# Weighed sums of a state-space layer kept in two halves, each begun by ScalarE and joined by TensorE

### What does this kernel compute?

```python
dt = softplus(einsum('bld,ed->ble', z, dt_w) + dt_b)
BC = einsum('bld,nd->bln', z, x_proj_w)
Bm, Cm = BC[..., :16], BC[..., 16:]
dA = exp(dt[..., None] * A)
dBz = (dt * z)[..., None] * Bm[:, :, None, :]
h = scan(dA, dBz)                       # h[l] = dA[l] * h[l-1] + dBz[l]
y = einsum('bldn,bln->bld', h, Cm) + z * Dp
```

### What does the change do?

The 16 states are split into two halves of 8 (`HALF`). Each half has its own sum in `acc`, and ScalarE writes the first product of each (states 0 and 8) where VectorE added state 8 before. TensorE turns the four token tiles of the first half into the same place of `pY` in slots 3, 3, 4 and 5 (`half_turn`), and the second half in slots 4 to 7 as before. To make room for the larger `acc`, `Bt` has no memory of its own: it lies in the first 32 partitions of `hT`, and the copy into `hT` waits for the store of the `Bt` before.

```diff
--- before.py
+++ after.py
@@ -714,7 +714,9 @@
 CT = CH // P
 CHUNKS = T // CH
 UNITS = N * EB
-WEIGHED = UNITS - CT
+HALF = N // 2
+FIRST = 2 * CT
+WEIGHED = UNITS - FIRST
 F_LAST = F - (FB - 1) * P
 
 TURN_LAG, SUM_LAG, KEEP_LAG = 5, 7, 1
@@ -727,7 +729,7 @@
     "z": (21, 25, 29, 33), "residual": 25, "B": (33, 34), "B_copy": 37, "C": 39, "C_copy": 41,
     "dt": (36, 38, 41, 43, 45, 47, 49, 51), "dt_exp": (41, 46, 50, 54), "dt_log": (42, 47, 51, 55),
     "dt_ln": (44, 49, 53, 57), "dt_low": (44, 49, 53, 57), "dt_sum": (45, 50, 54, 58), "dtz": (46, 51, 55, 59),
-    "skip": (1, 2), "sum_turn": (4, 5, 6, 7), "ssm": (9, 10, 11, 11), "out": (12, 13, 14, 15),
+    "skip": (1, 2), "half_turn": (3, 3, 4, 5), "sum_turn": (4, 5, 6, 7), "ssm": (9, 10, 11, 11), "out": (12, 13, 14, 15),
     "back_squares": (16, 18), "xa": (16, 18), "base": (17, 19), "back_mean": 19, "back_rms": 20, "back_row": 21, "back_turn": 22,
     "hnT": 24, "ffn_gate_product": (25, 29, 35, 40, 44, 48), "ffn_up_product": (27, 31, 37, 42, 46, 50),
     "ffn_exp": (27, 31, 37, 42, 46, 50), "ffn_ln": (27, 31, 37, 42, 46, 50),
@@ -781,9 +783,9 @@
         dt = sb("dt", [P, 2, EB, CH])
         dtz = sb("dtz", [P, 2, EB, CH])
         C = sb("C", [P, 2, CT, N])
-        Bt = sb("Bt", [2 * N, CH])
+        Bt = hT[0:2 * N, 0, :]
         Bn = sb("Bn", [P, 2, CH])
-        acc = sb("acc", [P, CT, DI])
+        acc = sb("acc", [P, 2, CT, DI])
         xa = sb("xa", [P, CT, D])
         hnT = sb("hnT", [P, DC, CH])
         ff = sb("ff", [P, FB, CH])
@@ -895,10 +897,11 @@
 
             before = v // UNITS
             v %= UNITS
-            if v < CT:
-                wait(eng, s_first, (c + before) * CT + v + 1)
+            half, at = v // (HALF * EB), v % (HALF * EB)
+            if at < CT:
+                wait(eng, s_first, (c + before) * FIRST + half * CT + at + 1)
             else:
-                wait(eng, s_acc, (c + before) * WEIGHED + v - CT + 1)
+                wait(eng, s_acc, (c + before) * WEIGHED + v - (half + 1) * CT + 1)
 
         def chunks(eng, slots):
 
@@ -1078,6 +1081,7 @@
                         act.wait_ge(s_fullF[d], c * F_USES[d] + 1)
 
                         wait(act, s_fullF[0], c * F_USES[0])
+                        wait(act, s_bt, 16 * c)
                         a.activation(hT[:, d, :], pF[d][:, :], ACT.Copy, scale=w["norm1"][:, d:d + 1]).then_inc(s_hT, 1)
                 for b in range(EB):
                     n = c * EB + b
@@ -1167,13 +1171,15 @@
                 wait(act, s_scan, U - A_BANKS + 1)
                 a.activation(dA[u % A_BANKS][:, :], dt[:, q, k, :], ACT.Exp, scale=negA[:, k * N + n:k * N + n + 1]).then_inc(s_dA, 1)
 
-            def weigh_first(v, c, q):
-
+            def weigh_first(half, t, c, q):
+
+                v = half * HALF * EB + t
                 act.wait_ge(s_ht, c * UNITS + v + 1)
                 act.wait_ge(s_C, c + 1)
                 if not isinstance(c, int) or c > 0:
-                    act.wait_ge(s_yT, (c - 1) * CT + v + 1)
-                a.activation(acc[:, v, :], pH[v % HT_BANKS][:, :], ACT.Copy, scale=C[:, q, v, 0:1]).then_inc(s_first, 1)
+                    act.wait_ge(s_yT, (c - 1) * CT + t + 1)
+                a.activation(acc[:, half, t, :], pH[v % HT_BANKS][:, :], ACT.Copy,
+                             scale=C[:, q, t, half * HALF:half * HALF + 1]).then_inc(s_first, 1)
 
             def keep_state(u, c):
 
@@ -1188,8 +1194,9 @@
                     kept = u - KEEP_LAG
                     if kept % EB == EB - 1 and (kept >= 0 or has_back):
                         keep_state(kept, c)
-                    if 0 <= u - SUM_LAG < CT:
-                        weigh_first(u - SUM_LAG, c, q)
+                    for half in range(2):
+                        if 0 <= u - SUM_LAG - half * HALF * EB < CT:
+                            weigh_first(half, u - SUM_LAG - half * HALF * EB, c, q)
                     if has_front:
                         front(u, c + 1, 1 - q)
                     if has_back:
@@ -1280,11 +1287,16 @@
                     for b in (0, 1):
                         t_.matmul(pY[b][:, :], skip[:, b, :], z[:, q, b, :], start=True, stop=False)
                 for t in range(CT):
+                    if u == AT["half_turn"][t]:
+
+                        pe.wait_ge(s_acc, WEIGHED * c + WEIGHED // 2)
+                        for b in range(EB):
+                            t_.matmul(pY[b][:, t * P:(t + 1) * P], acc[:, 0, t, b * P:(b + 1) * P], ident, start=False, stop=False)
                     if u == AT["sum_turn"][t]:
 
                         pe.wait_ge(s_acc, WEIGHED * (c + 1) - CT + t + 1)
                         for b in range(EB):
-                            last = t_.matmul(pY[b][:, t * P:(t + 1) * P], acc[:, t, b * P:(b + 1) * P], ident, start=False, stop=(t == CT - 1))
+                            last = t_.matmul(pY[b][:, t * P:(t + 1) * P], acc[:, 1, t, b * P:(b + 1) * P], ident, start=False, stop=(t == CT - 1))
                         last.then_inc(s_yT, 1)
                 for t in range(CT):
                     if u == AT["out"][t]:
@@ -1428,11 +1440,11 @@
             def weigh(v, c, q):
 
                 n, t, q, V = of(c, q, v)
-                if n == 0:
+                if n % HALF == 0:
                     return
                 dve.wait_ge(s_ht, V + 1)
                 taken(dve, v - CT, c)
-                v_.scalar_tensor_tensor(acc[:, t, :], pH[v % HT_BANKS][:, :], C[:, q, t, n:n + 1], acc[:, t, :],
+                v_.scalar_tensor_tensor(acc[:, n // HALF, t, :], pH[v % HT_BANKS][:, :], C[:, q, t, n:n + 1], acc[:, n // HALF, t, :],
                                         op0=ALU.mult, op1=ALU.add).then_inc(s_acc, 1)
 
             def slots(c, q, has_front, has_back):
```

### What did one profiled run look like?

One profiled execution on the slowest core, in us unless ns is written; L12 is line 12 of the kernel. 1 busy time (PEld: TensorE's weight loads), 2 busy tenths in 40 slices (PEclk: granted clock), 3 DMA queues, 4 the chain that ended last, 5 costly groups with the idle time before them and its releaser, 6 DMA issues. The chain is left out here.

```text
span 2499.5 us, 31915 instructions
## 1 busy us (share of the span) xinstructions
PE 2221.2 (89%) x8668; PEld 1345.7 (54%) x8669; DVE 1427.2 (57%) x2086; ACT 952.5 (38%) x1747; POOL 1308.6 (52%) x1094
## 2 busy tenths in 40 slices
PE   6999999999657798989889888977769999999998
PEld 3555666666333545555555546464534555666665
DVE  5212222222189999999999999999435122222222
ACT  3111221222355665657576666655223111212221
POOL 1631444444157868686778777786203703444443
PEclk9999999999869799999899999998889999999999
DMA  5323222222211101111110101111033322222222
GB/s 197 105 104 105 44 44 46 43 45 44 61 43 35 51 31 50 41 47 44 44 43 31 60 31 51 31 51 30 22 125 109 127 82 47 44 46 43 46 44 34
DMA packets 94343, 144.77 MB, mean 58 GB/s; under 512 B 13808, under 2 KB 69808, under 8 KB 91792
## 3 DMA queue, kind: packets, MB, share of 16 engines
q1 hardware_dynamic: 62800, 105.87, 12.8%
q0 software_dynamic: 31424, 37.53, 9.2%
HBM read 102.70 MB, written 40.65 MB: 57 GB/s over the span
## 5 line engine op out<-in xcount | busy, mean ns | idle before, releaser
L1027 POOL TENSOR_TENSOR b_dB<-b_dtz,b_Bn 128x512 f32<-128x512 f32 x512 | 654.7, 1283 | 295.3 <-DVE b_h L1425 246.3
L1425 DVE TENSOR_TENSOR_SCAN b_h<-b_dA,b_state,b_dB 128x512 f32<-128x512 f32 x512 | 647.4, 1269 | 10.6 <-ACT b_dA L1168 3.4
L1211 PE MATMUL b_pH<-const,b_h 128*128 128x128 f32 x2048 | 334.8, 291 | 186.3 <-DVE b_acc L1435 152.9
L1168 ACT ACTIVATE b_dA<-b_dt,b_negA 128x512 f32<-128x512 f32 x512 | 352.1, 688 | 337.3 <-DVE b_h L1425 331.8
L1211 PEld LDWEIGHTS b_pH<-const,b_h 128*128 128x128 f32 x2048 | 248.9, 148 | 374.0 <-issue 153.1
L1435 DVE SCALAR_TENSOR_TENSOR b_acc<-b_pH,b_C,b_acc 128x512 f32<-128x512 f32 x480 | 348.9, 727 | 16.1 <-PE b_pH L1211 13.2
L320 POOL DMA_INDIRECT x<-a_ys,a_slot_ids x71 | 112.5, 1584 | 153.5 <-DVE a_ys L692 142.0
L320 POOL DMA_INDIRECT out<-c_ys,c_slot_ids x71 | 112.3, 1582 | 153.6 <-DVE c_ys L692 142.0
L661 DVE TENSOR_TENSOR c_hs<-c_sg,c_pU 128x512 f32<-128x512 f32 x71 | 48.8, 687 | 237.9 <-PE c_pU L455 237.9
L661 DVE TENSOR_TENSOR a_hs<-a_sg,a_pU 128x512 f32<-128x512 f32 x71 | 48.8, 687 | 236.8 <-PE a_pU L455 236.8
L312 POOL DMA_INDIRECT c_xs<-normed_c,c_slot_ids x71 | 69.3, 977 | 155.3 <-PE c_pX L446 154.1
(11 more groups left out here) (302 smaller groups left out, 3552.3 us busy)
## 6 DMA issues: line engine op xcount, KB each, us to landing
b_Bn<-b_rows SPq DMA_DIRECT2D x128, 256.0 KB, 3.3
Wa<-moe SPq DMA_DIRECT2D x9, 1536.0 KB, 7.6
Wc<-moe SPq DMA_DIRECT2D x9, 1536.0 KB, 7.4
a_x_all<-x SPq DMA_DIRECT2D x8, 512.0 KB, 8.5
normed_a<-a_xnb SPq DMA_DIRECT2D x8, 512.0 KB, 2.9
x<-a_ys SPq DMA_DIRECT2D x16, 256.0 KB, 2.1
b_xf<-x SPq DMA_DIRECT2D x8, 512.0 KB, 4.8
b_xb<-x SPq DMA_DIRECT2D x8, 512.0 KB, 3.9
```

Source lines behind the costliest of these rows:

```text
L1027: g.tensor_tensor(dB[:, u % B_BUFS, :], dtz[:, q, k, :], Bn[:, n % 2, :], ALU.mult).then_inc(s_dB, 1)
L1168: a.activation(dA[u % A_BANKS][:, :], dt[:, q, k, :], ACT.Exp, scale=negA[:, k * N + n:k * N + n + 1]).then_inc(s_dA, 1)
L1211: last = t_.transpose(bank[:, i * P:(i + 1) * P], part, ident)
L1425: v_.tensor_tensor_scan(h[:, n % H_BUFS, k, :], dA[u % A_BANKS][:, :], dB[:, u % B_BUFS, :], initial=state[:, n, k:k + 1], op0=ALU.mult, o ...
```

### How long did it take before?

| what | before |
|---|---|
| time, median of 3 runs | 2502.74 us (2502.51 to 2503.71) |
| profiled execution, time | 2501.29 us |
| profiled execution, span | 2499.5 us |
| PE busy | 2221.2 us (89%) |
| DVE busy | 1427.2 us (57%) |
| POOL busy | 1308.6 us (52%) |
| ACT busy | 952.5 us (38%) |
| granted TensorE clock, mean | 0.957 |

### What was predicted before the run?

VectorE was taken to set the pace in the state-space stage. Chunk starts 7 x 1.4 = +9.8, middle 0, last chunk -2.9, tail about +1 gave +8 us: 2510 us, 8 times in 10 between 2501 and 2518.

### What happened to the run time?

Run time stayed within half a per cent, up by 0.44%.

The changed kernel takes 2512.63 us (median of 6 runs, 2511.67 to 2513.55), the kernel before, timed beside it, 2502.94 us (2502.51 to 2504.07). The ratio is 1.0044, with a 95% interval of 1.0033 to 1.0054: slower by 9.7 us of medians.

A forecast was written before the change was run, and what follows sets the result against it.

The forecast's parts named there:

- two mechanisms: Chunk starts: new TensorE turns delay sums and decays, +1.4 us in seven chunks; slots 39 to 42: 2.9 us saved become nothing.
- tail: After the last chunk's scans: about +1 us, for one TensorE turn coming late.
- chunk 0: First chunk: no term of its own; as one of seven softplus chunks its slots 39 to 42 were to save nothing.
- this step: Middle of seven chunks, slots 39 to 42: ScalarE, packed by softplus, takes two new copies; the 2.9 us saved become nothing.
- one late turn: Tail of the stage: a single delayed TensorE turn, about +1 us.

### Why was the prediction right?

The forecast was 2510 us, between 2501 and 2518; 2512.63 us were measured. Its two mechanisms were shown, the first almost to the size. Two small terms were mis-sized with opposite signs (tail +4.0 us, chunk 0 -3.2 us), and that the time came so near to 2510 us is in part luck.

**The main cause: the new turns on TensorE.** The forecast said that four more turned sums per chunk, 3.6 us, would delay the old sums, then ScalarE's first weighings and the decays behind them, and leave about 1.4 us in each of seven chunks. The scans of slots 8 to 11 came 10.6 us later over seven chunks, 1.5 us each. With the new turns alone taken out (states 0 to 7 are then missing from the sum; all else of the change stayed in) this delay was 0.0 us, and the kernel ran at 0.9989 of the kernel before where the changed one ran at 1.0044. That difference is 14 us of 2502.

**The saving that was not one.** The forecast said that the 2.9 us per chunk taken from VectorE in slots 39 to 42 become nothing in seven chunks, since ScalarE's chain of softplus and decays ends 0.8 us before the scan that needs it. In the six chunks in which both neighbours run beside the scan, 0.2 us remained in all; the scans of slots 43 and 44 now wait 1.07 and 1.63 us for their decays. The forecast had the scan of slot 44 come about 0.5 us later than before, and it came 0.6 us later on average; that these chunks still ended even is luck, since a softplus instruction on VectorE then ran 0.6 us shorter (last section). When VectorE was given the first product of the second half again, 23.2 us of work, the middle of those six chunks grew by 0.2 us in all. The last chunk, without softplus, was said to keep its 2.9 us; it kept 3.0 us in slots 39 to 45.

**What the forecast left out of this step.** It named ScalarE's queue as the reason. TensorE is the other part. With the second half begun at state 7, where in the kernel before ScalarE is busy 4.36 of 7.33 us but TensorE 7.20, 0.46 us per chunk were kept of the 2.6 taken; at state 13, where ScalarE is busy 3.49 of 7.50 us but TensorE all 7.50, none; at state 6, where ScalarE is busy 5.53 and TensorE 7.46 of 9.04 us, 1.3 us. VectorE was busy 7.33 of 7.33, 7.29 of 7.50 and 9.04 of 9.04 us in these places. So a share near 1.0 on VectorE did not mean that its time was worth anything: where TensorE was as full, little or nothing was kept, and two banks between it and VectorE let the one lead the other by two slots only. ScalarE's part shows alone in chunk 0, which has softplus but no feed-forward: TensorE was busy 6.55 of 9.30 us there before, and still only 0.9 of the 2.6 us were kept up to the scan of slot 44, as the scan of slot 43 waited 1.25 us for its decay.

**The tail.** The forecast put +1 us there, "one late turn"; it was 5.0 us. All four turns of the first half run bare behind the last scan: eight groups 0.45 us apart, 3.6 us. In the program order of the tail they stand behind the skip products, which follow the last turns of the scan, so that none is hidden. The first turned sum and the last start 3.1 us apart in the kernel before (L1287), and 6.7 us apart in the changed one (L1294 and L1299):

```profile
1783.93 0.61 PE L1287 MATMUL b_pK<-const,b_acc 128*128 128x128 f32 x4
...
1787.06 0.61 PE L1287 MATMUL b_pF<-const,b_acc 128*128 128x128 f32 x4
```

```profile
1789.42 0.61 PE L1294 MATMUL b_pK<-const,b_acc 128*128 128x128 f32 x4
...
1796.12 0.61 PE L1299 MATMUL b_pF<-const,b_acc 128*128 128x128 f32 x4
```

The other 1.4 us lie in the feed-forward behind it, where the mean granted clock of TensorE was 0.89 of its upper level (2.4 GHz), not 0.93, with the same products in the same order; it was 0.89 also with the new turns taken out, so they did not cause these 1.4 us. With the second half begun at state 7 the whole tail, new turns included, ran at 0.93 as before and took 76.5 us, not 78.6. What sets the clock there was not found.

**Chunk 0.** The forecast gave it nothing; it became 3.2 us shorter. Slots 39 to 45 came out 0.05 us shorter, but by luck: of the 0.9 us kept up to slot 44, one instruction of softplus in slot 44 took 0.84 back, at 1.57 us where it took 0.73 before. That instruction runs shorter or longer by when GpSimd works (below). In the last two of the chunk's four it took 1.77 and 1.78 us before and 0.68 us after, which is 2.2 of the 3.2 us. Another 0.8 us lie in slot 19, where VectorE waited 0.7 us for TensorE before and not after; why is open. So most of this is the phase between two engines, and not the saved weighings. Slots 43 and 44 of chunk 0, after (VectorE):

```profile
787.65 1.28 DVE L1437 TENSOR_TENSOR_SCAN b_h<-b_dA,b_state,b_dB 128x512 f32<-128x512 f32 x1 [1.25 <-ACT b_dA L1172]
...
791.72 1.57 DVE L1409 SCALAR_TENSOR_TENSOR b_eo<-b_eo,b_ea 128x512 f32<-128x512 f32 x1
```

The sum: starts +10.6, middle -0.2, slots 46 to 63 +1.1, chunk 0 -3.2, chunk 7 behind its start -3.4, tail +5.0 make +9.9 us. The rest of the 12.0 us between the two profiled executions is -0.7 us in the other slots and the 2.9 us before the first scan and behind the stage. The two executions lie further apart than the medians (12.0 against 9.7 us).

The Trainium skill, "Perfetto Trace Analysis", section "Identifying the Most-Contended Engine", says to find the engine with the highest occupancy and to optimize it first; for TensorE it wants other measures than occupancy. Here VectorE is the busiest in the stage (1040.9 of the 1065.7 us from the first scan to the end of the last; TensorE 888.8), and the trace agrees only in part: the same work taken from it was worth 1.3 us a chunk, or nothing, by what the other engines had to do in those slots.

### What carries over to other kernels?

Before work is taken from a full engine, look in the very slots where it is taken at how far behind the next two engines are: here a lead of 0.8 us on a chain that gained two instructions was used up at once. Work that moves to another engine is priced there at what stands behind it in that engine's queue, and in the ramp and tail of a loop, where nothing hides it. If only the place is free to choose, take the work where the other engines' busy time is well under the window's length; here six states instead of eight in the first half turned a loss of 9.7 us into no difference from the kernel before (7.3 us of it by the new place; 2.7 us at the starts of chunks, for a reason that was not found).

### What did the runs show of the hardware?

One VectorE instruction, `eo - 1 - ea` on two SBUF tiles (L1409; L1397 before), took 0.69 us in the first chunk's front, where no GpSimd instruction ran beside it, and 0.68 to 1.78 us elsewhere. In 26 of these other 28 in the changed kernel a GpSimd product was under way as it started, and it ended 0.55 us after that product had ended. In the other two it started within 0.02 us of a product's end: it took 0.68 us, and the GpSimd product beside it took 1.83 us and not 1.27. One pair of the first kind from the kernel before, and one from the changed kernel (timeline):

```profile
1331.81 1.26 POOL L1027 TENSOR_TENSOR b_dB<-b_dtz,b_Bn 128x512 f32<-128x512 f32 x1
1332.27 1.36 DVE L1397 SCALAR_TENSOR_TENSOR b_eo<-b_eo,b_ea 128x512 f32<-128x512 f32 x1
```

```profile
1335.98 1.27 POOL L1030 TENSOR_TENSOR b_dB<-b_dtz,b_Bn 128x512 f32<-128x512 f32 x1 [1.05 <-DVE b_h L1437]
1337.06 0.74 DVE L1409 SCALAR_TENSOR_TENSOR b_eo<-b_eo,b_ea 128x512 f32<-128x512 f32 x1
```

The first starts 0.46 us into the product, which ends at 1333.07, and ends at 1333.63; the second starts 0.19 us before the product's end at 1337.25 and ends at 1337.80. The 0.6 us between them are those that slot 44 gave back in the middle of the changed kernel. The Trainium skill, "SBUF — State Buffer", section "SBUF: two separate sides", says that VectorE with two SBUF inputs and GpSimd hold a shared pair of ports exclusively, for a whole instruction, whichever starts first. The traces agree, with about 0.55 us left behind the product's end. A change of phase between the engines thus moved single slots by 0.6 to 1.2 us in either direction, and such a slot by itself says nothing of the saved weighings.
